# A transformer layer on eight cores: the attention front's static order laid out anew, GpSimd's drain moved, the second tile's keys and values made early

### What does this kernel compute?

```
x = x + attention(layernorm(x))      # 16 heads of 64, causal, x is [16, 2048, 1024]
n = layernorm(x)
h = bit_linear(n, w1)                # rows rounded to 8 bits by their maximum,
h = silu(depthwise_conv3(h) + b)     # weights to -1, 0, 1 by their mean magnitude
x = x + bit_linear(h, w2)            # w1 is [4096, 1024], w2 is [1024, 4096]
```

### What was edited?

The simulation in `plan_front` is rewritten: one `idle_piece` chooses VectorE's background work when VectorE is idle and the inputs are known to be there, transfers are modelled with their megabytes, the slots of the rows are a fixed sequence, TensorE's waiting time for an exponent is filled through `idle`, and the durations are set anew. In the prologue the second tile's xT, N, K and V are offered as pieces too; `flush` at the end of a pass insists on the next tile's work only. The second tile's turned rows lie in `post`, which later holds x2, xq16 and xqT. GpSimd's drain stands ahead of the weight transfers. In the feed-forward, `place` gives the first 32 chunks four PSUM places, two of them in the banks of the product with w2.

```diff
     def put(eng, item, dur, after=0.0):
-        clock[eng] = max(clock[eng], after + 0.15) + dur
+        clock[eng] = max(clock[eng], after + HOP) + dur
...
+    xf = [("L", n) for n in range(9)]
+    for t in range(1, NTL):
+        for u in range(4):
+            xf.append(("R", 4 * (t - 1) + u))
+            if 4 * (t + 1) + u + 1 < NU:
+                xf.append(("L", 4 * (t + 1) + u + 1))
...
+    def idle_piece():
+        n = state["xm"]
+        if n < NU and known(("rs1", n)) and (n == 0 or known(("xT", n - 1), 0.0)):
+            state["xm"] += 1
+            at["xm", n] = put("dve", ("xm", n), 0.85)
+            rows_free(("L", n), at["xm", n])
+            return True
...
-        while idle_work and clock["dve"] <= clock["pe"]:
-            idle_work.pop(0)()
+        while clock["dve"] <= clock["pe"] and idle_piece():
+            pass
...
+    def idle(limit):
+
+        while clock["pe"] < limit:
+            if state["open"] is None and not start_job():
+                clock["pe"] = min(limit, clock["pe"] + 0.2)
+                advance()
+            else:
+                run_piece()
...
-        if t + 1 < NTL:
+        if q < NTL and t != 0:
             new += [("N", 4 * q + i) for i in range(2)] + [("K", 8 * q + i) for i in range(8)]
+        if q < NTL:
             new += [("B", q)] + [("N", 4 * q + i) for i in range(2, 4)]
-            new += [("Q", 8 * q + i) for i in range(8)] + [("V", 8 * q + i) for i in range(8)]
+            new += [("Q", 8 * q + i) for i in range(8)]
+        if q < NTL and t != 0:
+            new += [("V", 8 * q + i) for i in range(8)]
+        if t == -1:
+            new += [("xT", n) for n in range(4, 8)] + [("N", 4), ("N", 5)]
+            new += [("K", n) for n in range(8, 16)] + [("V", n) for n in range(8, 16)]
...
-        if t + 1 < NTL:
-            flush(lambda k, n: k in "KQVNBO")
+        if q < NTL:
+            tile = dict(K=8, Q=8, V=8, N=4, B=1)
+            flush(lambda k, n: k == "O" or k in tile and n < (t + 2) * tile[k])
...
-    pend += [("O", 8 * t + i) for i in range(8)] + [("xqT", 4 * t + u) for u in range(4)]
+    pend += [("xqT", 4 * t + u) for u in range(4)] + [("O", 8 * t + i) for i in range(8)]
...
+    post = fa("a_post", [128, 5120], BF16)
+    x2, xq16, xqT = post[:, 0:2 * D], post[:, 2 * D:3 * D].bitcast(F16), post[:, 3 * D:5 * D]
+    xhat_of = lambda t: post[:, 0:4 * D] if t == 1 else xhat
...
             gp.memset(zpad[:, :], 0.0).then_inc(pads_set, 1)
+            gp.drain()
             for i, (W, t_w) in enumerate(((KW, t_kw), (VW, t_vw), (QW, t_qw), (OW, t_ow))):
                 for q in range(4):
                     gp.dma_start(out=W[:, q * 2048:(q + 1) * 2048],
                                  in_=t_w[:, q * 2048:(q + 1) * 2048]).then_inc(w_loaded[i][q], 16)
-            gp.drain()
...
+    def place(G):
+
+        if G < 32 and G % 4 >= 2:
+            return ops, (G % 2) * 1024
+        return hps, (G % 2) * 1024
...
             def w1_chunk(G):
-                po = (G % 2) * 1024
+                bank, po = place(G)
...
-                if G >= 2:
+                if G >= 34:
                     pe.wait_ge(silu_out, G - 1)
+                elif G >= 4:
+                    pe.wait_ge(silu_out, G - 3)
...
+                if m == 0:
+                    pe.wait_ge(silu_out, 32)
```

More of the change, by code:

```diff
@@ L49, in plan_front @@
     NU = 4 * NTL
+    NEVER = 1e9
     steps = [(t, hp, kc) for t in range(NTL) for hp in range(8) for kc in range(4 * (t % NP + 1))]
@@ L52, in plan_front @@
     order = dict(pe=[], act=[], dve=[], pool=[], sp=[])
-    clock = dict(pe=0.0, act=0.0, dve=0.0, pool=0.0)
-    state = dict(seq=0, open=None, piece=0, wunit=0, wcredit=0.0)
+    clock = dict(pe=0.0, act=0.0, dve=0.0, pool=0.0, sp=0.0, dma=0.0)
+    state = dict(open=None, piece=0, stats=0, xm=0, quant=0, wsum=0, terna=0, ternb=0, pace=0,
+                 square=0, ndone=0)
     later = []
-    idle_work = []
+    halves = []
     at = {}
@@ L59, in plan_front @@
     pend = []
-    xf_first, xf_final = {}, {}
-    sp = []
+    xf = [("L", n) for n in range(9)]
[4 more added lines that the diff above has]
+                xf.append(("L", 4 * (t + 1) + u + 1))
+    xf += [("R", 4 * (NTL - 1) + u) for u in range(4)]
+    xf_slot = {what: k for k, what in enumerate(xf)}
     PIECES = dict(xT=1, K=8, Q=8, V=8, N=4, B=1, turn=1, O=9, xqT=1, OB=8, W=1)
+    COST = dict(xT=0.6, K=0.225, Q=0.225, V=0.225, N=0.225, B=0.1, turn=0.35, O=0.225, xqT=0.75,
+                OB=0.225, W=0.3)
@@ L64, in plan_front, with when @@
     count = dict.fromkeys(PIECES, 0)
-    COST = dict(xT=0.55, K=0.216, Q=0.216, V=0.216, N=0.216, B=0.1, turn=0.3, O=0.216, xqT=0.7,
-                OB=0.216, W=0.3)
+    HOP = 0.2
     def put(eng, item, dur, after=0.0):
-        clock[eng] = max(clock[eng], after + 0.15) + dur
-        state["seq"] += 1
+        clock[eng] = max(clock[eng], after + HOP) + dur
         order[eng].append(item)
         return clock[eng]
-    def put_sp(item, seq=None):
-        state["seq"] += 1
-        sp.append((state["seq"] if seq is None else seq, len(sp), item))
+    def when(time, fn):
+        later.append((time, len(later) + 1e-3 * len(jobs), fn))
+        later.sort(key=lambda e: e[0])
@@ new lines, in known, with transfer, start, load_rows @@
+    def known(key, margin=HOP):
+        return at.get(key, NEVER) + margin <= clock["pe"]
+    def transfer(item, megabytes, after, margin, key=None):
+        def start():
+            clock["sp"] = max(clock["sp"], clock["pe"]) + 0.35
+            clock["dma"] = max(clock["dma"], clock["sp"]) + megabytes / 0.17
+            order["sp"].append(item)
+            if key is not None:
+                at[key] = clock["dma"] + 2.2
+        when(after + margin, start)
+    def load_rows(k, after):
+        if k < len(xf):
+            transfer(("xf", k), 0.524, after, 0.8, ("xf", k))
@@ new lines, in rows_free @@
+    def rows_free(what, after):
+        load_rows(xf_slot[what] + XF_SLOTS, after)
+    def idle_piece():
[5 more added lines that the diff above has]
+            return True
+        n = state["stats"]
+        if n < min(NU, state["xm"] + 1) and known(("xf", xf_slot["L", n])):
+            state["stats"] += 1
+            end = put("dve", ("stats", n), 1.75)
+            at["rs1", n] = put("pool", ("rs1", n), 1.0, end)
+            return True
+        n = state["quant"]
+        if n < NU and known(("rs2", n)) and (n == 0 or known(("xqT", n - 1), 0.0)):
+            state["quant"] += 1
+            at["xq", n] = put("dve", ("quant", n), 2.4)
+            if n % 4 == 3:
+                transfer(("g1", n // 4), 0.05, at["xq", n], 1.0)
+            return True
+        if halves:
+            kind, i = halves.pop(0)
+            end = put("dve", (kind, i), 1.1 if kind == "min2" and i % 2 else 0.72)
+            if kind == "min2" and i % 2:
+                at["rs2", i // 2] = put("pool", ("rs2", i // 2), 1.0, end)
+            return True
+        w = state["ternb"]
+        if w < TERN and known(("terna", w)):
+            state["ternb"] += 1
+            end = put("dve", ("ternb", w), 0.5)
+            load_weight(SUMS + w + W_SLOTS, end)
+            return True
+        w = state["wsum"]
+        if w < min(SUMS, state["pace"]) and known(("wl", w)):
+            state["wsum"] += 1
+            end = put("dve", ("wsum", w), 0.72)
+            load_weight(w + W_SLOTS, end)
+            return True
+        return False
@@ L78, in advance, with load_weight, idle_pool @@
+    def load_weight(w, after):
+        if w < SUMS + TERN:
+            transfer(("wload", w), 0.262, after, 0.8, ("wl", w))
+    def idle_pool():
+        w = state["terna"]
+        if w < min(TERN, state["pace"] - SUMS) and known(("wl", SUMS + w)):
+            state["terna"] += 1
+            at["terna", w] = put("pool", ("terna", w), 1.55)
+            return True
+        return False
     def advance():
@@ L80, in advance @@
             later.pop(0)[2]()
-        while idle_work and clock["dve"] <= clock["pe"]:
-            idle_work.pop(0)()
-    def when(time, fn):
-        later.append((time, len(jobs) + state["seq"], fn))
-        later.sort(key=lambda e: e[:2])
+        while clock["dve"] <= clock["pe"] and idle_piece():
+            pass
+        while clock["pool"] <= clock["pe"] and idle_pool():
+            pass
     def pe(item, dur, after=0.0):
         clock["pe"] = max(clock["pe"], after) + dur
-        state["seq"] += 1
@@ L91, in pe @@
         order["pe"].append(item)
         advance()
[L94 to L124, removed]
@@ L127, in ln2_half @@
[L127 to L152, removed]
+    def squares():
+        while True:
+            m = state["square"]
+            if ("kq", m) not in at or m // 4 > state["ndone"]:
+                return
+            state["square"] = m + 1
+            at["sq", m] = put("pool", ("sq", m), 1.06, at["kq", m])
@@ L157, in finished @@
         if kind == "xT":
```

(156 more changed lines are left out.)

### What does the profiler show before the change?

How to read it: one execution, slowest core, us unless ns; L and a number is a source line. 1 busy time by engine, 2 the same in 40 slices (tenths; PEclk the granted TensorE clock), 3 DMA queues, 4 the chain that set the end, 5 groups by cost and what they waited for, 6 DMA issues and landing times. The chain is left out here.

```text
span 2572.3 us, 46030 instructions; the slowest of 8 cores (2551.9 to 2572.3 us)
## 1 busy us (share of the span) xinstructions
PE 2165.3 (84%) x16194; PEld 1231.3 (48%) x16194; DVE 1270.4 (49%) x2270; ACT 911.3 (35%) x1066; POOL 843.6 (33%) x1185
## 2 busy tenths in 40 slices
PE   0688878888777878888864768999999999999998
PEld 0344434444433444444432545666666666666653
DVE  0234636447435452513434667464656556474744
ACT  0244446666642445568840432111111111111110
POOL 1221110201011111014731335455555546463710
PEclk9999899999888999989986999999999999999999
DMA  9211454435523422323544430100101010100011
GB/s 163 43 50 46 109 69 136 95 96 129 103 62 73 34 66 18 75 9 98 160 81 72 144 113 24 46 25 27 44 26 46 25 46 25 46 26 21 12 43 41
DMA packets 94820, 165.31 MB, mean 64 GB/s; under 512 B 17544, under 2 KB 42248, under 8 KB 94600
## 3 DMA queue, kind: packets, MB, share of 16 engines
q1 hardware_dynamic: 92296, 153.97, 25.4%
q0 software_dynamic: 2304, 8.39, 2.0%
HBM read 137.14 MB, written 33.58 MB: 66 GB/s over the span
## 5 line engine op out<-in xcount | busy, mean ns | idle before, releaser
L904 ACT ACTIVATE a_pt<-a_lp,a_cb 128x1024 bf16<-128x1024 f32 (+3 forms) x640 | 614.3, 988 | 468.3 <-PE a_lp L732 245.4
L1485 POOL TENSOR_SCALAR f_dg<-c_idb,h_c 128x128 bf16<-128x128 bf16 x768 | 556.5, 740 | 541.7 <-PE f_hp L1397 519.2
L1385 PE MATMUL f_hp<-h_x,h_w 128*128 128x257 bf16 x2048 | 478.7, 275 | 55.4 <-ACT f_h L1466 33.8
L1436 PE MATMUL f_op<-f_w2q,f_hq 128*128 128x512 fp8e4 x2048 | 490.8, 382 | 19.0 <-DVE f_hq L1582 9.8
L1466 ACT ACTIVATE f_h<-f_hp,h_c 128x512 bf16<-128x512 f32 x256 | 176.1, 688 | 864.7 <-PE f_hp L1397 864.7
L1387 PE MATMUL f_hp<-h_x,h_w 128*128 128x257 bf16 x2048 | 479.7, 277 | 0.0
L1514 DVE TENSOR_TENSOR f_h<-f_hp,h_c 128x514 bf16<-128x514 f32 x256 | 177.2, 692 | 391.3 <-PE f_hp L1387 391.3
L1436 PEld LDWEIGHTS f_op<-f_w2q,f_hq 128*128 128x128 bf16 x2048 | 198.8, 98 | 272.4 <-issue 46.0
L775 PE MATMUL a_fp<-h_c,h_w 128*128 128x512 bf16 x1024 | 278.4, 399 | 50.0 <-DVE a_tt L1096 24.0
L750 PEld LDWEIGHTS a_av<-a_v,a_pt 128*128 128x128 bf16 x4352 | 214.8, 101 | 198.4 <-issue 119.3
L750 PE MATMUL a_av<-a_v,a_pt 128*128 128x65 bf16 x4352 | 250.2, 199 | 61.0 <-DVE a_at L1085 59.5
(11 more groups left out here) (115 smaller groups left out, 1877.5 us busy)
## 6 DMA issues: line engine op xcount, KB each, us to landing
a_ws<-w SPq DMA_DIRECT2D x192, 256.0 KB, 3.3
a_xf<-x SPq DMA_DIRECT2D x64, 512.0 KB, 4.3
f_wst<-w SPq DMA_DIRECT2D x32, 512.0 KB, 3.9
out<-f_ob SPq DMA_DIRECT2D x32, 512.0 KB, 3.0
h_x<-xq_s SPq DMA_DIRECT2D x8, 1028.0 KB, 6.9
x_s<-a_x SPq DMA_DIRECT2D x32, 256.0 KB, 4.7
xq_s<-a_xt SPq DMA_DIRECT2D x16, 512.0 KB
f_x<-x_s SPq DMA_DIRECT2D x32, 256.0 KB, 3.7
```

Of the source, the lines that this page charges most:

```text
L904: act.activation(ptil[:, (st % 4) * 1024:(st % 4 + 1) * 1024].rearrange("p (h q) -> p h q", h=2)[:, :, o:512], Lps[:, (st % 2) * 1024:(st ...
L1385: pe.matmul(hps[:, po:po + 257], wsl, xqt[:, xo + fc * 514:xo + fc * 514 + 257], start=(fc == 0), stop=(fc == 7))
L1436: h = pe.matmul(ops[:, bank * 512:(bank + 1) * 512], hq[:, hc * 512 + v * 128:hc * 512 + (v + 1) * 128], w2q[:, hc * 1024 + oh * 512:hc * ...
L1485: h = gp.tensor_scalar(dgb[:, (C % 3) * 384 + j * 128:(C % 3) * 384 + (j + 1) * 128], ident_bf[:, :], cw_t[:, j * 32 + hc:j * 32 + hc + 1] ...
```

### How fast was the old version?

| what | before |
|---|---|
| median of the runs | 2566.55 us |
| profiled execution, its own time | 2573.79 us |
| its span on the slowest core | 2572.3 us |
| busy share: TensorE, VectorE, ScalarE, GpSimd | 84%, 49%, 35%, 33% |
| DMA busy, tenths, first four slices of 64.3 us | 9 2 1 1 |
| TensorE busy, tenths, the same slices | 0 6 8 8 |
| idle before the product with w1 | 55.4 us, of it 33.8 us for the silu |

### What was predicted before the run?

TensorE was taken to set the pace, its idle time being what can be won: 2566 - 58 - 30 - 17 = 2461 us, raised to 2468 us for some chance that the drain was not the holder; range 2410 to 2530 us.

### Did it help?

Run time went down by 4.0%.

| what | before | after |
|---|---|---|
| median of the runs | 2566.55 us | 2468.55 us (2466.0 to 2470.35) |
| ratio to before | 1 | 0.960, interval 0.9537 to 0.9663 |
| profiled span of the slowest core | 2572.3 us | 2466.8 us |

The account below looks back on a forecast made before the run.

Parts of the forecast that it names:

- 58 us off the prologue: Before the first logits: earlier turning and the second tile's work in gaps cut TensorE's idle time, minus 58 us.
- 30 us off attention: Attention tiles: better ordering returns part of TensorE's waits, such as 59.5 us for normalised attention, minus 30 us.
- 17 us off the feed-forward: First feed-forward tile: four banks remove TensorE's 25.4 us wait for the silu, until VectorE limits, minus 17 us.
- turning can begin near 20 us: Prologue: with the drain ahead of the weight transfers, turning starts near 20 us instead of 72.4 us, paced by arriving weights.
- the drain waits for the weights: Prologue: GpSimd's drain behind sixteen weight transfers was read as waiting for them, holding the scale of the normalised rows.
- The second tile's keys and values in the prologue: Prologue: 128 matmuls, about 28 us, fill TensorE's gaps there instead of extending the first attention tile.
- poor durations: Attention: TensorE's waits were put down to an order laid out with poor durations; better ordering gives minus 30 us.
- VectorE is the next limit: First feed-forward tile: once the silu wait goes, VectorE, also rounding weights, limits the gain to 17 us.
- The way to the other side: Issuing transfers holds GpSimd 70 us, prologue gains about 8, VectorE's waiting in line costs 40: near 2581 us; slower, chance 0.05.

### Why the total came out right and its parts did not

The forecast was 2468 us and the kernel takes 2468.55 us, a ratio of 0.960. The agreement is luck: two errors, of 60 and 70 us, cancel. The forecast took 58 us off the prologue, 30 us off attention and 17 us off the feed-forward.

**The main cause.** The gain lies in attention tiles one to six, which shrank from 955.8 to 856.2 us. The planner that fixes the order of every engine's instructions used to believe that a row tile is there as soon as its load can start. VectorE's list therefore held norm statistics of rows still on their way, 82.0 us of waits in 17 places, and what stood behind them (emptying PSUM, normalising attention) was late for TensorE. The new planner adds the transfer's own time, and the waits are gone. Taking only this back out of the changed kernel brought 74.8 us of waits and 949.3 us for the six tiles; putting only this into the kernel before, on the same chip, left 1.7 us of waits and 885.8 us, with a ratio of 0.969 for the whole. On another chip, two kernels that differ only in this took 2556.0 and 2483.7 us. So most of the 100 us is this one assumption about arrival. The rest of the new planner may add 12 to 14 us in the six tiles: on one chip they took 885.8 us with the arrival alone and 873.9 and 871.4 us in two runs with the whole new planner.

**Prologue, forecast -58 us, measured +2.5 us.** The measured figure takes in the first attention tile. The forecast wanted TensorE's idle time before the first logits down from 88 to 30 us; it was 92.3 us and became 88.3 us. The step that failed is "turning can begin near 20 us" (turning is the transpose of the normalised rows on TensorE) once GpSimd's drain stands ahead of the weight transfers. That the drain waits for the weights was read rightly. But the scale of the first norm holds a second drain between its two instructions. It now waits instead: the sum ran at 10.67 us, the power at 67.82 us, and turning began at 69.6 us instead of 72.4 us. That drain was in the code and was overlooked. It was also not enough to see it. In the changed kernel VectorE stood until 55.4 us as well, for a small constant loaded behind the first rows:

```profile
55.43 0.17 DVE L1201 CAST a_vb<-a_vbf 128x8 bf16<-128x8 f32 x1 [46.91 <-DMA a_vbf<-vbias]
```

With that drain replaced by a semaphore, and the small constants loaded first, turning began at 32.2 us, yet the first logits came at 160.2 us, against 161.8 us in the changed kernel. The fourth row tile was missing until 79.8 us: its slot was free at 32 us, but SyncE was issuing six small padding stores until 69.36 us and issued the load behind them. The forecast checked one holder and not the next ones behind it.

**The second tile's keys and values in the prologue.** The forecast had them fill idle gaps there. The gaps were before 70 us, where no rows are turned, so the prologue grew and the first tile shrank by about the same: 162.5 and 67.0 us instead of 146.6 and 80.4 us. With this part alone undone the first tile ended less than 1 us away, at 228.9 instead of 229.5 us.

**Attention, forecast -30 us, measured -99.6 us.** The direction and the kind of wait were right: VectorE late because of an order laid out with wrong times. The forecast blamed poor durations, and what counted was when rows arrive. The term was mis-sized by a factor of three. The forecast took half of one row, TensorE's 59.5 us of waits for normalised attention. All of TensorE's waits for VectorE in these six tiles were 116.7 us and became 45.0 us; with the arrival put in alone they were 74.8 us, and back at 110.9 us with it taken out. TensorE's idle time in these tiles fell by 70.6 us. The other 29.0 us are shorter busy time of TensorE for the same work, at a mean granted clock of 0.96 instead of 0.92. The forecast named the clock, at 0.93 against 0.99 in a dense stage, but put no price on it.

**Feed-forward, forecast -17 us, measured -21.1 us.** Right in mechanism and size. Four PSUM places took the first tile from 123.1 to 102.0 us and removed the wait of 25.4 us for the silu; alone they gave 102.7 us and a ratio of 0.994. As forecast VectorE is the next limit, with 15.0 us of new waits for its scaled rows.

**Not in the sum.** From the last exponent to the first product with w1 the changed kernel takes 72.3 us, before 59.6 us. TensorE's last wait before w1 grew in it from 16.7 to 25.0 us, and its wait for quantised rows from 10.0 to 16.0 us. In four kernels with the new planner this stretch took 72 to 75 us, in four with the old one 60 to 69 us. Which part of the new end does it was not tried.

**The way to the other side.** The forecast's strongest way to a slower kernel was GpSimd held for 70 us by issuing the sixteen weight transfers, with VectorE waiting in line behind late data. Issuing takes only 8.7 us (1.94 to 10.65 us). VectorE in line behind late data is a true mechanism of this kernel; the change removed it rather than brought it.

### What carries over to other kernels?

When a static order is laid out by a simulation, check first the times at which it believes transfers to have landed: here an operation on VectorE that waited for a transfer made what stood behind it late, and its price showed under other names, in TensorE's waits. Before a saving at the start is counted, follow the chain past the holder that is removed: to the next drain, the next constant, and the list of the engine that issues the loads. Price the idle time and the granted clock of a stage together.

### What did the runs show of the hardware?

A drain on GpSimd lasted until GpSimd's own transfers were done: 56.95 us between two instructions, ending at 67.82 us, while issuing had ended at 10.65 us and the last of the transfers landed at 67.0 us. In the kernel before the last one landed at 69.4 us and the instruction behind the drain began at 70.29 us. The Trainium skill (Perfetto Trace Analysis, "DMA Instruction — SWDGE (GPSIMD)") says that the profile ends such a transfer's record when its descriptors are written and not when the data has moved. The trace agrees: the last four weight pieces, recorded from 8.53 to 10.65 us, have a median of 50.8 us to landing.

SyncE's list can hold up a load before it is issued. With the drain between the two instructions replaced and the constants loaded first, six padding stores of at most 2 KB took SyncE from 9.00 to 69.36 us to issue while GpSimd's weight transfers were under way; the first took 0.62 us, the longest two 27.33 and 22.10 us. The row load behind them then landed in 10.3 us. Why the stores took so long to issue was not tried.

A load can also be late by another queue's traffic: in the same run the first row tile of 512 KB, issued at 5.7 us beside the weights, landed after 22.6 us. The median of all row tiles there is 4.1 us.

Gaps came with slower matmuls behind them. In the last attention tile of the changed kernel, behind a wait of 3.54 us, the same pair of logits matmuls took 0.61 us instead of 0.39 until 1229.7 us, at a granted clock of 0.50, the lower of its two levels (1.2 of 2.4 GHz); then it was 0.97. In tiles one to six TensorE's busy time for the same work was 787.1 us with 168.7 us of idle time, at granted clock 0.92, and 758.1 us with 98.1 us of it, at 0.96. With the belief in instant rows put back the stage took 949.3 us and had clock 0.91 again.
